# A new order of the front of an attention and feed-forward kernel, with two attention tiles turned by DMA instead of TensorE

### Which function is being tuned?

```python
def reference(x, ctx, Wq, bq, Wk, bk, W_up, W_down, W_gate, W_expert):
    q = einsum('bnc,dc->bnd', ctx, Wq) + bq              # 512 x 128 each
    k = einsum('bnc,dc->bnd', ctx, Wk) + bk
    attention = softmax(einsum('bnd,bmd->bnm', q, k))    # 512 x 512
    x = x + einsum('bln,bmn->blm', layernorm(x), attention)
    y = layernorm(x)
    logits = einsum('bsd,ed->bse', y, W_gate)            # 8 experts
    rw = softmax(top_k(logits, 2)[0])
    shared = einsum('bsd,od->bso', relu(einsum('bsd,od->bso', y, W_up)), W_down)
    return x + shared + sum(rw, -1) * einsum('bsd,do->bso', y, W_expert)
```

### What does the change do?

The loads are reordered: the weights of q and k come ahead of the first context, and the first transposed x comes in two transfers. The first projection begins with one half of the context, and its query goes to two banks, so that ScalarE and VectorE can follow without a wait between them. Half of the casts of the second context go to ScalarE, and that batch's projection is spread between later steps. VectorE's cast of the second half of the transposed x goes behind the second tile's maximum. The attention tiles 2 and 3 of the first batch are scaled and split row by row, and then turned by two DMA transposes, which are issued ahead of the loads of the up weights; their eight TensorE transposes go, as do the four products with zeros. The next batch's energies 0 to 2 go ahead of the first transposes of y. VectorE takes the split of the last quarter of the expert weights from GpSimd. In every batch the third and fourth y tiles' split goes further ahead among the maxima. The diff is cut to its core.

```diff
+        first_parts = ((1, slice(0, L), proj_bank(0, 1)), (0, slice(0, P), big[3]), (0, slice(P, L), proj_bank(0, 0)))
...
+            sp.dma_start(wqkb[:], WqkbT).then_inc(wqk_in, 16)
             load_ctx(0)
-            sp.dma_start(wqkb[:], WqkbT).then_inc(wqk_in, 16)
             load_ctx(1)
-            load_xT(0)
+            sp.dma_start(xT_sb[:, halves[0], :], xT[0][:, halves[0], :]).then_inc(xT_in, 16)
+            sp.dma_start(xT_sb[:, halves[1], :], xT[0][:, halves[1], :]).then_inc(xT0b_in, 16)
             load_x(0)
             sp.dma_start(wexpg[:], Wexpg).then_inc(wexp_in, 16)
+            for m in (2, 3):
+                sp.wait_ge(attn0_split, m - 1)
+                sp.dma_start_transpose(attnT[:, :, m * P:(m + 1) * P], attn[:, m, :]).then_inc(attnT0_in[m - 2], 16)
             sp.dma_start(wup[:], WupT).then_inc(wup_in, 16)
...
-            def project_second_high():
-                pe.wait_ge(ctx_hi_ready, 2)
-                for i in range(2):
...
+            def project_second_high(i):
+                pe.wait_ge(ctx1_hi_ready, 2)
+                for c in range(CT):
+                    pe.matmul(proj_bank(1, i)[:], wqk_hi[:, c, i, :], ctx_hi[1][:, c, :], start=(c == 0), stop=False)
+                    pe.matmul(proj_bank(1, i)[:], wqk_lo[:, c, i, :], ctx_hi[1][:, c, :], start=False, stop=False)
...
-                        pe.wait_ge(turned_split, KT)
+                        pe.wait_ge(turned_split, 2)
...
+                pe.wait_ge(ctx0a_hi_ready, 1)
                 pe.wait_ge(wqk_hi_ready, 1)
-                for i in (1, 0):
-                    for c in range(CT):
-                        pe.matmul(proj_bank(0, i)[:], wqk_hi[:, c, i, :], ctx_hi[0][:, c, :], start=(c == 0), stop=False)
+                hi_hi(0)
                 pe.wait_ge(wqk_split, 1)
-                for i in (1, 0):
-                    for c in range(CT):
-                        pe.matmul(proj_bank(0, i)[:], wqk_lo[:, c, i, :], ctx_hi[0][:, c, :], start=False, stop=False)
+                lo_hi(0)
+                pe.wait_ge(ctx0b_hi_ready, 1)
+                hi_hi(1)
+                lo_hi(1)
+                pe.wait_ge(ctx_split, 1)
+                for i, cols, to in first_parts:
+                    pe.matmul(to[:, cols], wqk_hi[:, 0, i, :], ctx_lo[0][:, 0, cols], start=False, stop=False)
                 pe.wait_ge(ctx_split, CT)
-                for i in (1, 0):
-                    for c in range(CT):
-                        mm = pe.matmul(proj_bank(0, i)[:], wqk_hi[:, c, i, :], ctx_lo[0][:, c, :],
-                                       start=False, stop=(c == CT - 1))
-                    mm.then_inc(proj_ready, 1)
+                for i, cols, to in first_parts:
+                    pe.matmul(to[:, cols], wqk_hi[:, 1, i, :], ctx_lo[0][:, 1, cols],
+                              start=False, stop=True).then_inc(proj0_ready, 1)
...
-            def mix_first(tiles):
-                pe.wait_ge(turned_split, KT)
-                for t in tiles:
-                    mix_product(t, slice(2 * P, D)).then_inc(mix_ready, 1)
+            def mix_first():
+                pe.wait_ge(attnT0_in[0], 16)
+                for t in (0, 1, 2):
+                    mix_product(t, slice(2 * P, 3 * P))
+                pe.wait_ge(attnT0_in[1], 16)
+                for t in (0, 1, 2):
+                    mix_product(t, slice(3 * P, D)).then_inc(mix_ready, 1)
+                mix_product(3, slice(2 * P, D)).then_inc(mix_ready, 1)
...
-                    pe.wait_ge(wexp_split, KT)
+                    pe.wait_ge(wexp_split, KT - 1)
+                    pe.wait_ge(wexp3_split, 1)
...
             project_first()
-            project_second_high()
             energies_first()
-            project_second_low()
+            project_second_high(0)
             pe.wait_ge(constants_ready, 2)
             turn_first(0)
-            keep_warm(low(0), 4)
+            project_second_high(1)
 
...
+            turn_first(1)
             pe.wait_ge(turned_split, 1)
...
-            turn_first(1)
             pe.wait_ge(xT_split, 2)
...
-            for t in range(2, LT):
-                pe.wait_ge(exp_ready, t + 1)
-                mix_product(t, slice(0, P))
-            turn_first(2)
+            pe.wait_ge(exp_ready, 3)
+            mix_product(2, slice(0, P))
             pe.wait_ge(turned_split, 2)
-            for t in range(LT):
+            for t in range(3):
                 mix_product(t, slice(P, 2 * P))
-                if t == 0:
-                    turn_first(3)
-            mix_first((0, 1, 2, 3))
+            pe.wait_ge(exp_ready, 4)
+            mix_product(3, slice(0, 2 * P))
+            project_second_low()
+            mix_first()
+            energies(1, (0, 1, 2))
             turn_y_first(0)
-            energies(1, (0, 1, 2))
+            energies(1, (3,))
             turn_y_first(1)
-            energies(1, (3,))
-            expert(0, (0, 1, 2))
-            gates(0)
+            expert(0, (0, 1))
+            gates(0, (0, 1))
...
+            act.wait_ge(ctx_in[0], 16)
+            nc.scalar.copy(ctx_hi[0][:, 1, :], ctx_sb[0][:, 1, :]).then_inc(ctx0b_hi_ready, 1)
             act.wait_ge(bias_ready, 1)
             qk_high_first()
+            act.wait_ge(ctx_in[1], 16)
+            nc.scalar.copy(ctx_hi[1][:, 0, :], ctx_sb[1][:, 0, :]).then_inc(ctx1_hi_ready, 1)
...
@@ -622,26 +663,25 @@
             turned_high(0)
             normalize_first(1)
             exps(0, 2)
+            turned_high(1)
+            attn_high_first(2)
             exps(0, 3)
-            turned_high(1)
-            normalize_first(2)
-            normalize_first(3)
+            attn_high_first(3)
+            weight_high(wexp_in, wexp_hi[:, 3, :], wexp[:, 3, :], wexp3_hi_ready)
             weight_round(wexp_scaled, 1, wexp_hi[:, 0, :], wexp[:, 0, :], wexp_hi_ready)
-            turned_high(2)
+            qk_high(1)
             weight_round(wexp_scaled, 2, wexp_hi[:, 1, :], wexp[:, 1, :], wexp_hi_ready)
-            turned_high(3)
-            qk_high(1)
-            weight_round(wexp_scaled, KT, wexp_hi[:, halves[1], :], wexp[:, halves[1], :], wexp_hi_ready)
+            weight_round(wexp_scaled, 3, wexp_hi[:, 2, :], wexp[:, 2, :], wexp_hi_ready)
             weight_scale(wexp_in, wgate, wgate_scaled)
+            norm_first(0)
+            weight_round(wgate_scaled, 1, wgate_hl[:, :, 0, :], wgate, wgate_hi_ready)
+            norm_first(1)
+            y_turned_high(0)
+            norm(0, 2)
+            y_turned_high(1)
+            norm(0, 3)
+            exps(1, 0)
             weight_high(wup_in, wup_hi[:], wup[:], wup_hi_ready)
-            weight_round(wgate_scaled, 1, wgate_hl[:, :, 0, :], wgate, wgate_hi_ready)
-            norm_first(0)
-            y_turned_high(0)
-            norm_first(1)
-            y_turned_high(1)
-            norm(0, 2)
-            exps(1, 0)
-            norm(0, 3)
...
+                        norm(b, 3)
                         exps(b + 1, 0)
-                        norm(b, 3)
...
+            def scale_first(m):
+                inverse_first(m)
+                dve.wait_ge(row_inv_ready, m + 1)
+                nc.vector.tensor_scalar(row_scale[:, 0, m:m + 1], row_inv[:, 0, m:m + 1], A_SCALE, None,
+                                        ALU.mult).then_inc(row_scale0_ready, 1)
...
+            def attn_low_first(m):
+                dve.wait_ge(attn0_hi_ready, m - 1)
+                nc.vector.scalar_tensor_tensor(out=attn[:, m, D:2 * D], in0=ex[:, m, :], scalar=row_scale[:, 0, m:m + 1],
+                                               in1=attn[:, m, 0:D], op0=ALU.mult, op1=ALU.subtract).then_inc(attn0_split, 1)
...
             dve.wait_ge(ctx_in[0], 16)
-            nc.vector.tensor_copy(ctx_hi[0][:], ctx_sb[0][:]).then_inc(ctx_hi_ready, 1)
-            dve.wait_ge(ctx_hi_ready, 1)
-            nc.vector.tensor_tensor(ctx_lo[0][:, 0, :], ctx_sb[0][:, 0, :], ctx_hi[0][:, 0, :], ALU.subtract).then_inc(ctx_split, 1)
+            nc.vector.tensor_copy(ctx_hi[0][:, 0, :], ctx_sb[0][:, 0, :]).then_inc(ctx0a_hi_ready, 1)
             dve.wait_ge(wqk_hi_ready, 1)
             nc.vector.scalar_tensor_tensor(out=wqk_lo[:], in0=wqk, scalar=W_SCALE, in1=wqk_hi[:],
                                            op0=ALU.mult, op1=ALU.subtract).then_inc(wqk_split, 1)
+            dve.wait_ge(ctx0a_hi_ready, 1)
+            nc.vector.tensor_tensor(ctx_lo[0][:, 0, :], ctx_sb[0][:, 0, :], ctx_hi[0][:, 0, :], ALU.subtract).then_inc(ctx_split, 1)
+            dve.wait_ge(ctx0b_hi_ready, 1)
             nc.vector.tensor_tensor(ctx_lo[0][:, 1, :], ctx_sb[0][:, 1, :], ctx_hi[0][:, 1, :], ALU.subtract).then_inc(ctx_split, 1)
-            dve.wait_ge(ctx_in[1], 16)
-            nc.vector.tensor_copy(ctx_hi[1][:], ctx_sb[1][:]).then_inc(ctx_hi_ready, 1)
             dve.wait_ge(bias_ready, 1)
             qk_low_first()
+            dve.wait_ge(ctx_in[1], 16)
```

(149 more changed lines are left out.)

11 lines of the change are left out of this document (4 added, 7 removed).

### What does the profiler show before the change?

The page is one execution under the profiler, slowest core; times in us unless marked ns, Lnnn a source line. Parts: engine busy times, 40 slices in busy tenths (PEclk is TensorE's granted clock), DMA queues, the critical chain, the costliest instruction groups (busy, mean ns, idle before and its releaser), DMA issues.

```text
span 206.6 us, 3063 instructions
## 1 busy us (share of the span) xinstructions
PE 199.9 (97%) x1138; PEld 98.0 (47%) x1138; DVE 132.4 (64%) x303; ACT 88.9 (43%) x150; POOL 62.4 (30%) x66
## 2 busy tenths in 40 slices
PE   7988999999999999999999999999999999999994
PEld 2327984354444444454444444454444444544443
DVE  2695999989932588676842478875863693036322
ACT  3349967779600253847700072856600541044000
POOL 1279596918860122000680021000460321000000
PEclk9999999999999999999999999999999999999999
DMA  5997400599172122599053113398002059300022
GB/s 193 378 427 276 205 2 3 105 320 164 26 254 102 51 54 51 105 302 206 2 201 149 57 37 68 69 266 174 5 0 102 0 103 103 103 0 0 3 102 102
DMA packets 32223, 25.12 MB, mean 122 GB/s; under 512 B 27984, under 2 KB 28240, under 8 KB 30800
## 3 DMA queue, kind: packets, MB, share of 16 engines
q1 hardware_dynamic: 32208, 24.93, 43.3%
HBM read 13.91 MB, written 4.19 MB: 88 GB/s over the span
## 4 chain that ended last, share of the span: by engine, by line
PE 83%; DVE 11%; ACT 2%; DMA 2%; issue 1%; ACTq 0%; DVEq 0%
PE big L266 26%; PE big L268 26%; PE big L267 26%; PE big L437 2%; DMA yT<-y_hl 2%; DVE stats L749 1%; DVE x L746 1%; DVE attnT L714 1%; DVE row_max L695 1%; DVE stats L727 1%; DVE xT_hi L834 1%; PE big L404 1%; DVE qk_lo L682 1%; PE big L406 1%; ACT qk_hi L525 1%; DVE yT L766 1%
## 5 line engine op out<-in xcount | busy, mean ns | idle before, releaser
L563 ACT ACTIVATE x<-x,neg_mean 128x512 f32<-128x512 f32 x16 | 11.5, 719 | 54.0 <-DVE neg_mean L755 54.0
L927 POOL TENSOR_TENSOR xT_lo<-xT_sb,xT_hi 128x1024 f16<-128x1024 f32 x8 | 16.9, 2131 | 37.9 <-ACT xT_hi L517 37.2
L939 POOL TENSOR_TENSOR rstd<-var,minus_half 128x1 f32<-128x1 f32 x16 | 10.7, 668 | 53.8 <-DVE neg_mean L755 53.8
L266 PE MATMUL big<-attnT,xT_hi 128*128 128x512 f16 (+2 forms) x88 | 26.7, 316 | 0.0
L267 PE MATMUL big<-attnT,xT_hi 128*128 128x512 f16 (+2 forms) x88 | 26.7, 316 | 0.0
L268 PE MATMUL big<-attnT,xT_lo 128*128 128x512 f16 (+2 forms) x88 | 26.7, 316 | 0.0
L816 DVE SCALAR_TENSOR_TENSOR base<-big,base 128x512 f32<-128x512 f32 (+1 forms) x17 | 11.2, 660 | 24.2 <-PE big L268 24.2
L267 PE MATMUL big<-wdown_lo,hT_hi 128*128 128x512 f16 (+1 forms) x68 | 24.9, 366 | 0.0
L268 PE MATMUL big<-wdown_hi,hT_lo 128*128 128x512 f16 (+1 forms) x68 | 24.9, 366 | 0.0
L266 PE MATMUL big<-wdown_hi,hT_hi 128*128 128x512 f16 (+1 forms) x68 | 24.9, 366 | 0.0
L266 PE MATMUL big<-wexp_hi,yT 128*128 128x512 f16 x64 | 24.3, 379 | 0.4 <-DMA yT<-y_hl 0.4
(11 more groups left out here) (128 smaller groups left out, 341.2 us busy)
## 6 DMA issues: line engine op xcount, KB each, us to landing
xT_sb<-in_xT SPq DMA_DIRECT2D x4, 1024.0 KB, 4.9
x_sb<-in_x SPq DMA_DIRECT2D x4, 1024.0 KB, 5.7
out<-base SPq DMA_DIRECT2D x15, 256.0 KB, 2.4
ctx_sb<-in_ctxT SPq DMA_DIRECT2D x4, 512.0 KB, 6.4
wexpg<-in_Wexpg SPq DMA_DIRECT2D x1, 1040.0 KB, 12.5
wup<-in_WupT SPq DMA_DIRECT2D x1, 1024.0 KB, 14.4
wdown<-in_WdownT SPq DMA_DIRECT2D x1, 1024.0 KB, 8.2
wqkb<-in_WqkbT SPq DMA_DIRECT2D x1, 257.0 KB, 3.6
```

The costliest lines, as they stand in the source:

```text
L266: pe.matmul(bank_out, lhs_hi(k), rhs_hi(k), start=(k == 0), stop=False)
L563: nc.scalar.activation(x2[:, t, :], x2[:, t, :], ACT.Identity, bias=neg_mean2[:, b, t:t + 1]).then_inc(x2_centred, 1)
L927: nc.gpsimd.tensor_tensor(xT_lo[:, half, :], xT_sb[:, half, :], xT_hi[:, half, :], ALU.subtract).then_inc(xT_split, 1)
L939: nc.gpsimd.tensor_tensor(rstd2[:, b, t:t + 1], var2[:, b, t:t + 1], minus_half[:, 0:1], ALU.pow).then_inc(rstd2_ready, 1)
```

### How long did it take before?

| engine | busy us | share of the span | instructions |
|---|---|---|---|
| TensorE, matmul | 199.9 | 97% | 1138 |
| VectorE | 132.4 | 64% | 303 |
| ScalarE | 88.9 | 43% | 150 |
| GpSimd | 62.4 | 30% | 66 |

### Did it help?

Change in run time: -0.56%.

The changed kernel takes 207.3 us (median of 6 runs, 207.1 to 207.69), and the kernel before took 208.36 us beside it: ratio 0.9944, 95% interval 0.9924 to 0.9964. That is 1.06 us faster. The profiled execution took 207.6 us, and its span is 205.5 us (206.6 us before).

A forecast was written before the change was run, and what follows sets the result against it. TensorE runs without pause from about 40 us, so the last wait before it, for the third y tile, was taken as the bound. Some 3 us of lead, mostly handed back, left about 1.4 us: 206.9 us, range 205.8 to 208.0.

The forecast's parts named there:

- The lead of the front: Before the first mix product: the cast it needs was to end at about 14.5 us, some 3 us earlier than before.
- wait for the cast alone: At the first mix product: it needs the cast, forecast to run from about 12.1 to about 14.5 us.
- q and k roundings that no longer wait for each other: In the front: roundings end earlier through separate banks; with the second maximum freed, first transpose at about 13, not 16.13 us.
- most of the lead is handed back: Up to the first residual: two tiles going by DMA take back most of some 3 us, leaving 1.4 us.
- the DMA transposes alone set the first residual: Second tile ready at about 20.3 us, landing at about 24.3 us; first residual 1.4 us earlier than 26.28 us.
- the added split of expert weights and the earlier y split cancel: On VectorE: the added split and the earlier split of the third y tile, about 0.7 us each, cancel.
- TensorE's spared work is no second gain: On TensorE: some 1.9 us of transposes and zero products spared add nothing, since it waits there.
- the path through the y tile: First residual at 26.28 us, third y tile out at 36.46 us, DMA 3.13 us, expert product at 39.64 us.

### Why was the prediction right, and which of its terms were not?

The prediction gave 206.9 us with a range of 205.8 to 208.0 us, and faster with a chance of 0.84. The time is 207.3 us, so time and direction are right. The mechanism is right in part, and some of its errors offset each other.

**The main cause is one move in VectorE's list: the cast of the second half of the transposed x goes behind the second row maximum.** Made alone in the kernel before, it gave 206.54 us against 208.28 us (ratio 0.9913, 0.9899 to 0.9926). Undone in the changed kernel, it gave 208.95 us, slower than the kernel before. The cast had held up the second maximum, and with it the exponentials and the turns behind them, for 2.3 us.

**All the rest of the change, taken together, costs about 0.7 us.** The move alone gains 1.74 us, the whole change 1.06 us; between the best runs of the two kernels (206.43 and 207.10 us) it is 0.67 us. The prediction had no such term: it did not ask what the cast's move would bring without the rest. Which part of the rest costs it was not isolated.

**The lead of the front was forecast at 3 us and measured 2.07 us.** The second maximum starts at 12.22 us in place of 14.29 us, and the first mix product at 15.47 us in place of 17.54 us. The prediction let the first mix product wait for the cast alone. The cast ended at 14.32 us, about as forecast (14.5 us), but the product stood behind the rounding of the first turned tile, which ended at 15.33 us, because the first transpose started at 14.07 us and not at about 13 us. The rest of the 3 us was to come from q and k roundings that no longer wait for each other; in the two profiled executions the first maximum starts at 11.25 and 11.21 us, so that term gave nothing there. But the first products ran at the slower of two paces in the profile after (last section) and mostly at the faster one before. At the faster pace the new order has the first maximum at 10.79 to 10.87 us and the old one at 11.17 and 11.25 us, at the slower pace 11.21 and 11.76 us. So some 0.3 to 0.55 us may come of the new front at like pace; it was not tried alone.

**That most of the lead is handed back was right; that the DMA transposes alone set the first residual was not quite.** The prediction had the second transposed tile arrive at about 24.3 us, and it landed at about 24.2 us. That is luck: it went out at 21.1 us and not at 20.3 us, and took 3.1 us to landing and not 4.0 us. TensorE was not free when it landed. The second projection's low part (about 0.9 us) and a column block of two other tiles (1.35 us) now stand ahead of the first mix tile's last product, against 0.9 us of turns saved, and TensorE came to that product at 24.55 us, 0.35 us behind the landing. From there to the first residual it took 0.88 us, where the prediction allowed 0.6 us. So the first residual came 0.85 us earlier and not 1.4 us earlier; this is the term that was mis-sized. With the tiles turned by TensorE again the first residual stood at the same place and the time was 208.0 us, so within the new order the DMA transposes are a small gain and not the cost. There it stood behind VectorE's split of the second batch's q and k, which waited 0.62 us for the late projection. So several paths end at nearly the same time ahead of the first residual, and taking the transposes out of them did not bring it earlier. That the new order of TensorE's work is the cost is read from the traces; no run isolated it.

**That the added split of expert weights and the earlier y split cancel was right.** From the first residual to the third y tile's DMA it took 10.18 us before and 10.02 us after. With the y split put back the tile went out 0.76 us later and the time was 207.62 us in place of 207.3 us, which the runs do not part. In the kernel before, with the cast moved, the earlier y split brought the up products no earlier (30.08 us behind the first maximum with it, 30.05 us without), and there it waited 0.47 us for ScalarE's rounding.

**That TensorE's spared work is no second gain was right for the path through the y tile.** Its idle ahead of the third expert product rose from 0.39 to 0.68 us, and 0.78 us of idle came up ahead of the first. What the prediction left out is that half of the gate products now fill that wait; the up products start 0.95 us earlier although the third expert product starts only 0.69 us earlier. With the gates in one piece the time was 207.49 us, not told apart from 207.3 us, because the up products also wait for the split of their weights, which ends at 42.05 us.

### What carries over to other kernels?

When many moves are made at once, try each alone on the old kernel as well as undone in the new one: here one moved cast was worth 1.7 us, and what surrounded it took 0.7 us back. An operation that nobody needs soon, standing in an in-order list between two that a chain needs, can cost that chain its whole duration; look for it ahead of the engine that idles. Work that fills a wait can turn into a cost as soon as the wait has gone from there and the work stands ahead of what the next engine wants.

### What was not expected of the hardware?

VectorE's cast is as long as GpSimd leaves it. In the kernel before it runs beside GpSimd's subtraction:

```profile
11.69 2.13 POOL L927 TENSOR_TENSOR xT_lo<-xT_sb,xT_hi 128x1024 f16<-128x1024 f32 x1 [0.49 <-ACT xT_hi L517]
```

That subtraction ends at 13.82 us and the cast of 2.34 us at 14.38 us. In the kernel after, these rows show the same twice, for the cast (13.08 us, 1.24 us) and for the split of an attention tile:

```profile
11.64 2.13 POOL L984 TENSOR_TENSOR xT_lo<-xT_sb,xT_hi 128x1024 f16<-128x1024 f32 x1 [10.13 <-ACT xT_hi L549]
...
16.49 2.28 POOL L974 TENSOR_TENSOR ctx_lo<-ctx_sb,ctx_hi 128x512 f16<-128x512 f32 x2
18.85 5.19 POOL L1006 TENSOR_SCALAR wexpg<-wexpg 128x512 f32<-128x512 f32 x3
```
```profile
17.93 1.39 DVE L767 SCALAR_TENSOR_TENSOR attn<-ex,row_scale,attn 128x512 f16<-128x512 f32 x1
...
20.37 0.75 DVE L767 SCALAR_TENSOR_TENSOR attn<-ex,row_scale,attn 128x512 f16<-128x512 f32 x1 [0.19 <-ACT attn L586]
```

Each of the three ends about 0.55 us behind the end of GpSimd's subtraction (13.82 to 14.38, 13.77 to 14.32 and 18.77 to 19.32 us). The same split took 0.75 us beside GpSimd's scaling. So the cast's place decides its price: 2.34 us when it starts 0.35 us into the subtraction, 1.24 us when it starts 1.44 us into it.

The Trainium skill, "SBUF — State Buffer", section "SBUF: two separate sides", says that VectorE and GpSimd share a pair of ports under a lock that is held for a whole instruction, for some forms of VectorE instruction. The trace agrees for the subtractions, by the three ends above. By that section a VectorE instruction with two inputs in SBUF is also blocked by a GpSimd instruction that reads SBUF and has started first. The trace does not agree here: the split at 20.37 us, with two such inputs, took 0.75 us beside a scaling that had started at 18.85 us. It was rather GpSimd that gave way: its three scalings took 1.49 to 1.82 us each, against 1.49 to 1.50 us in the kernel before, where no such split ran beside them.

The first projection products ran at two paces in different executions. The first row is of the kernel after, the second of the kernel with all tiles turned by TensorE, for the same three products:

```profile
5.42 1.06 PE L325 MATMUL big<-ctx_hi,wqk_hi 128*128 128x512 f16 x3
```
```profile
5.38 0.61 PE L322 MATMUL big<-ctx_hi,wqk_hi 128*128 128x512 f16 x3 [0.34 <-DVE ctx_hi L868]
```

The granted clock is full (1.00) in both, by the profile. The two kernels are alike up to there, and the slower start moves the first row maximum by 0.4 us (11.21 and 10.80 us), so traces of this front are compared from a common event and not from the start of the span.
